# One operand from PSUM for the one-hots of the sums and half of the leaks

**Trace summary.** The page is one execution under the profiler, slowest core; times in us unless marked ns, Lnnn a source line. Parts: engine busy times, 40 slices in busy tenths (PEclk is TensorE's granted clock), DMA queues, the critical chain, the costliest instruction groups (busy, mean ns, idle before and its releaser), DMA issues. The chain is left out here.

```text
span 2270.5 us, 54349 instructions
## 1 busy us (share of the span) xinstructions
PE 1641.8 (72%) x14443; PEld 1312.6 (58%) x14444; DVE 1531.3 (67%) x3410; ACT 841.1 (37%) x1476; POOL 1439.7 (63%) x1698
## 2 busy tenths in 40 slices
PE   0553988888888888888884677777775566666678
PEld 0222766666666666666663666666664455555555
DVE  3984655555555555555552688888889888888842
ACT  0101443433344444433332566666664111111111
POOL 0001777777777777777776688888885765555500
PEclk9986999999999999999997899999998899999965
DMA  3212655555555555555552555555552655555521
GB/s 89 69 46 60 192 177 181 176 181 181 179 181 180 179 176 184 176 180 178 181 179 103 135 124 126 125 125 126 126 125 57 153 152 147 147 148 148 141 68 45
DMA packets 358180, 320.56 MB, mean 141 GB/s; under 512 B 35946, under 2 KB 304556, under 8 KB 358146
## 3 DMA queue, kind: packets, MB, share of 16 engines
q1 hardware_dynamic: 258290, 184.34, 30.9%
q0 software_dynamic: 37632, 105.65, 12.8%
q10 hardware_dynamic: 62224, 30.16, 5.2%
HBM read 204.39 MB, written 116.00 MB: 141 GB/s over the span
## 5 line engine op out<-in xcount | busy, mean ns | idle before, releaser
L824 POOL DMA_INDIRECT sorted_rows<-rows,place x784 | 783.8, 1000 | 248.8 <-issue 185.0
L929 PE MATMUL psum<-w_edge,feat_t 128*128 128x256 f32 x1568 | 477.4, 386 | 0.0
L874 ACT COPY rows<-psum 128x1024 f32<-128x1024 f32 x196 | 198.4, 1012 | 570.9 <-DMA sorted_rows<-rows,place 345.1
L935 PE MATMUL psum<-windows,dst_hot_t 128*128 128x256 bf16 x2352 | 395.3, 276 | 0.0
L1462 PE MATMUL psum<-wm,one_s 128*128 128x136 f32 x1792 | 267.2, 292 | 134.3 <-DVE one_s L1478 121.3
L1447 POOL TENSOR_TENSOR wm<-msg,wm 128x512 f32<-128x512 f32 x224 | 251.5, 1128 | 164.5 <-ACT wm L1426 164.5
L1154 POOL TENSOR_TENSOR hid<-hid,attn 128x512 f32<-128x512 f32 x224 | 284.5, 1270 | 90.3 <-DVE hid L1174 90.3
L1462 PEld LDWEIGHTS psum<-wm,one_s 128*128 128x128 f32 x1792 | 223.7, 191 | 177.7 <-issue 171.9
L935 PEld LDWEIGHTS psum<-windows,dst_hot_t 128*128 128x128 bf16 x2352 | 227.0, 97 | 127.8 <-issue 0.3
L990 DVE TENSOR_TENSOR place<-place_f,pad_off 128x4 int32<-128x4 f32 x196 | 33.0, 168 | 396.8 <-DMA sorted_rows<-rows,place 396.4
L1106 PE MATMUL psum<-node_a,one_t 128*128 x896 | 182.6, 221 | 123.6 <-ACT one_t L1126 123.5
(11 more groups left out here) (167 smaller groups left out, 2822.7 us busy)
## 6 DMA issues: line engine op xcount, KB each, us to landing
half<-sorted_rows SPq DMA_DIRECT2D x448, 132.0 KB, 2.6
feat<-in_edge_attr SPq DMA_DIRECT2D x195, 256.0 KB
msg<-sorted_rows ACTq DMA_DIRECT2D x224, 128.0 KB, 2.5
msg<-sorted_rows SPq DMA_DIRECT2D x224, 128.0 KB, 2.6
windows<-dst_table SPq DMA_DIRECT2D x196, 128.0 KB, 2.1
sorted_rows<-rows,place POOLq DMA_INDIRECT x784
dst_table<-bm_out SPq DMA_DIRECT2D x50, 128.0 KB, 1.7
out<-xs SPq DMA_DIRECT2D x4, 640.0 KB
```

What stands on the lines that cost most here:

```text
L824: nc.gpsimd.indirect_dma_start(out=t.rows[:, :], out_offset=bass.IndirectOffsetOnAxis(ap=place[:, u, j:j + 1], axis=0), in_=rows[:, u, j * ...
L874: nc.scalar.copy(rows_view(u), prod_view(u)).then_inc(rows_ready[u], 1)
L929: last = nc.tensor.matmul(to, feat_t[:, u % 2, j * P:(j + 1) * P], t.w_edge[:, :], start=True, stop=not near)
L935: last = nc.tensor.matmul(to, dst_hot_t[:, u % 2, j * P:(j + 1) * P], part, start=False, stop=k == 2)
```

**Timings so far.**

| | before |
|---|---|
| median of 3 runs, us | 2274.91 |
| the profiled execution's own time, us | 2272.36 |
| its span in the profile, us | 2270.5 |
| TensorE matmuls (PE) busy, us | 1641.8 (72%) |
| VectorE (DVE) busy, us | 1531.3 (67%) |
| GpSimd (POOL) busy, us | 1439.7 (63%) |
| ScalarE (ACT) busy, us | 841.1 (37%) |
| one-hot of the sums, VectorE, 224 times | 248.2 us, 1109 ns each |
| leak, VectorE, 224 times | 231.8 us, 1035 ns each |

**Reference program.**

```python
hidden = ni @ ni_w.T + ni_b + (nj @ nj_w.T + nj_b) + (edge_features @ e_w.T + e_b)
hidden = jnp.where(hidden >= 0, hidden, NEG_SLOPE * hidden)          # NEG_SLOPE = 0.2
hidden = hidden.reshape(E, HEADS, HEAD_DIM)
attn_logits = jnp.einsum('ehd,hd->eh', hidden, attn_proj)
seg_max = jax.ops.segment_max(attn_logits, src, num_segments=N_NODES)
ex = jnp.exp(attn_logits - seg_max[src])
denom = jax.ops.segment_sum(ex, src, num_segments=N_NODES)
attn_scores = ex / denom[src]
messages = jnp.concatenate([nj, edge_features], axis=-1) @ msg_w.T + msg_b
messages = messages.reshape(E, HEADS, HEAD_DIM) * attn_scores[..., None]
agg = jax.ops.segment_sum(messages, src, num_segments=N_NODES)
```

**Change tried.** In the sums, ScalarE copies the row of lane numbers (128 x 128, f32) once into a fifth bank of PSUM, and VectorE's one-hot reads it there instead of in SBUF; the sums of the groups rotate through four banks instead of eight, with the count of the semaphore `added` set to match. In the logits stage the leak of the even groups (`on_tensor`) reads its first operand in PSUM, where TensorE left it, and its second one in SBUF, where ScalarE copied it; TensorE's next use of that bank waits for the leak instead of the copy. The leaks of the odd groups are as they were.

```diff
--- before.py
+++ after.py
@@ -1095,7 +1095,7 @@
                 def hidden(i, u):
 
                     pe.wait_ge(one_t_ready[u], i + 1)
-                    wait_back(pe, evicted, i, u, 4)
+                    wait_back(pe, leaky if on_tensor(u) else evicted, i, u, 4)
                     buckets_now = bucket_of.of_group(i, u)
                     for j in range(J):
                         b = buckets_now[j // K]
@@ -1171,7 +1171,8 @@
 
                 def leak(i, u):
                     dve.wait_ge(evicted[u], i + 1)
-                    v.scalar_tensor_tensor(hid[:, u, :], hid[:, u, :], SLOPE, hid[:, u, :],
+                    v.scalar_tensor_tensor(hid[:, u, :], hid_ps[u] if on_tensor(u) else hid[:, u, :],
+                                           SLOPE, hid[:, u, :],
                                            ALU.mult, ALU.max).then_inc(leaky[u], 1)
 
                 def head_sums(i, u):
@@ -1404,8 +1405,11 @@
         loaded, one_ready, exp_ready, wm_ready, tile_summed = map(
             sems, ("msg_loaded", "one_s_ready", "exp_ready", "wm_ready", "tile_summed"))
         added = sem("added")
-
-        sum_ps = [t.psum[:, u, 0:Q * WM] for u in range(W)]
+        lane_ready = sem("lane_ready")
+        BANKS = 4
+        lane_ps = t.psum[:, BANKS, 0:P]
+
+        sum_ps = [t.psum[:, u % BANKS, 0:Q * WM] for u in range(W)]
 
         with nc.Block() as block:
             @block.sync
@@ -1428,6 +1432,7 @@
                         t.logits[:, ds((i * W + u) * J * H, J * H)].rearrange("p (j h) -> p j h", j=J),
                         ACT.Exp, bias=t.less_top[:, :]).then_inc(exp_ready[u], 1)
 
+                nc.scalar.copy(lane_ps, t.lane[:, :]).then_inc(lane_ready, 1)
                 rows_of = OfUnits(nc, act, "row_a", t.unit_row, pl.E)
 
                 def load(i, u):
@@ -1471,13 +1476,14 @@
             def _(dve):
                 v = nc.vector
 
-                v.memset(t.nodes_flat[:, :], 0.0).then_inc(added, Q * (W - 1))
+                dve.wait_ge(lane_ready, 1)
+                v.memset(t.nodes_flat[:, :], 0.0).then_inc(added, Q * (BANKS - 1))
 
                 def one_hot(i, u):
                     wait_used(dve, tile_summed[u], i)
                     v.tensor_tensor(one[:, u, :].rearrange("p (j n) -> p j n", j=J),
                                     over(t.rel[:, ds((i * W + u) * J, J)], P),
-                                    under(t.lane[:, :], J), ALU.is_equal).then_inc(one_ready[u], 1)
+                                    under(lane_ps, J), ALU.is_equal).then_inc(one_ready[u], 1)
 
                 bucket_of = OfUnits(nc, dve, "bucket_s", t.unit_bucket, pl.NT - 1)
 
@@ -1486,7 +1492,7 @@
                     for q, b in enumerate(bucket_of.of_group(i, u)):
                         unit = (i * W + u) * Q + q
                         acc = t.nodes_flat[:, ds(b * WM, WM)]
-                        dve.wait_ge(added, unit + Q * (W - 1))
+                        dve.wait_ge(added, unit + Q * (BANKS - 1))
                         v.tensor_tensor(acc, acc, sum_ps[u][:, q * WM:(q + 1) * WM],
                                         ALU.add).then_inc(added, 1)
```

**Predicted.** VectorE was taken to set the pace of the sums; 224 groups x (1.76 - 1.44) us saves 72 us from 2275 us, with nothing from the logits: 2203 us, range 2182 to 2232.

**After the run.** The kernel now needs 3.8% less time.

The changed kernel took 2188.25 us (median of four runs, 2187.54 to 2188.98), beside 2274.73 us for the kernel before in the same comparison: 86.5 us less, a ratio of 0.9621 with a 95% interval of 0.9604 to 0.9637. The profiled execution has a span of 2185.6 us, 84.9 us less than before.

A forecast was written before the change was run, and what follows sets the result against it.

The forecast's parts named there:

- VectorE sets the pace of the sums: In the sums: VectorE busy 88.67 of 100 us, three instructions a group, so 1.76 us a group.
- part of its time is standing still behind GpSimd: In the sums: one-hots recorded with 1.09 us would each last about 0.69 us once the wait is gone.
- an exclusive access to SBUF: In the sums: two large SBUF operands need it, one operand in PSUM doesn't; one-hot 1.09 us against 0.69 us.
- The period after the change: In the sums: a group would take 1.44 us in place of 1.76 us.
- The saving: In the sums: 224 x (1.76 - 1.44) = 72 us.
- The upper value: In the sums: 1.47 us from the free one-hot to the next, 2011.43 to 2012.90 us.
- The two reasons given for the upper value: In the sums: registers are loaded every second group, and TensorE's own work is 1.18 us a group.
- The four banks: In the sums: four in place of eight cost nothing, since VectorE adds group g-4 before the one-hot of group g.
- the copy of the lanes: Copy for the sums' one-hot: costs under 1 us, once.
- The leaks: In the logits: no gain; the changed even leak already takes 0.69 us, the odd one, 1.38 us, stays.
- The reason given, that VectorE isn't the limit in the logits: In the logits: VectorE waits for ScalarE's late copy, so it isn't the limit; nothing expected.
- The strongest way to a slower kernel: In the sums: PSUM lane read takes twice 0.69 us, 1.94 us a group, 2315 us; chance of slower 0.03.

**Why the prediction was right, and where a term was off.**

The main cause, outright: in the sums, VectorE's one-hot of 128 x 512 f32 with both operands in SBUF stood still until GpSimd's multiplication beside it had ended. It was recorded with 1109 ns where the work takes 0.69 us, and VectorE was the engine that set the stage's pace. With the lane numbers in PSUM the one-hot takes 681 ns beside the same multiplication, a group of 512 edges takes 1.36 us in place of 1.76 us by the count of VectorE's instructions in 100 us, and the kernel 2188.25 us in place of 2274.73 us.

Point by point:

- The forecast was that VectorE sets the pace of the sums and that part of its time is standing still behind GpSimd. This held, and it is shown from both sides: with only the sums' part of the change in place the kernel took 2188.36 us; with everything but the one operand's place it took 2279.12 us beside 2276.65 us for the kernel before, and its sums 388.4 us beside 388.3 us; and with all operands left in SBUF but GpSimd's multiplication cut to a sixteenth it took 2188.82 us, with a one-hot of 699 ns. The same cut beside a one-hot that reads PSUM left the sums at 303.7 us, as against 304.3 us, so GpSimd's own length cost nothing there.

- The forecast took the stand for an exclusive access to SBUF. The trace of the kernel before bears it out: in a stretch of 80 us all 39 one-hots that start inside a multiplication end 0.54 to 0.55 us after its end, whenever they began. With shared, slower work the end would have moved with the start. The Trainium skill says the same on its page SBUF — State Buffer (section "SBUF: two separate sides"): whichever starts first, a GpSimd operation that reads SBUF or a VectorE operation with two SBUF inputs, has a shared pair of ports for its whole length, and the other waits. The trace agrees, with its constant 0.54 to 0.55 us.

- The period after the change was taken as 1.44 us, near the upper of two values, 1.25 and 1.47 us. This is the term that was off. From the first to the last of 224 one-hots the sums now take 304.3 us, 304.3 / 223 = 1.365 us a group, before 388.3 / 223 = 1.741 us. The saving was put at 72 us and is 224 x (1.741 - 1.365) = 84 us; the spans of the two profiled executions differ by 84.9 us. The upper value came from the one free one-hot that was looked at (2011.43 us in the trace before), with an idle 0.34 us ahead of it for no wait that the profile shows. I took the step behind it for an ordinary step free of GpSimd. It is the step behind the turn of the loop: the turn comes once in eight groups, and is there after the change too, with GpSimd out of the way, at 1961.21 us, again with 0.34 us and again with 1.46 us to the next one-hot. The eight steps of one turn after the change (1950.26 to 1961.21 us) are 1.46 us behind the turn, 1.31 us in the mean of the next six, and 1.66 us into the next turn, 1.37 us over all. So a turn adds to two steps in eight, and the other six lie near the lower value. The two reasons given for the upper value don't reach so far: with the registers loaded every second group the mean of the six is 1.31 us, and TensorE's own work is 86.92 / 220 x 3 = 1.19 us a group.

- The four banks were expected to cost nothing, and the copy of the lanes under 1 us. Both held: the sums take 304.3 us with four banks, and took 304.9 us with eight when GpSimd's multiplication was cut in the kernel before; the copy takes 0.27 us, and the clearing of the accumulators, which waits for the copy, starts after 4.76 us of idle time where it was 4.41 us.

- The leaks were expected to bring nothing, since the changed ones never stood still. This held: the kernel before with the even leaks alone changed had a ratio of 0.9993 (0.9984 to 1.0003). The reason given, that VectorE isn't the limit in the logits, is shown by the changed kernel with the odd leaks too reading PSUM: all leaks took 0.69 us, 79 us less on VectorE, and the time was 2186.09 us, 2 us less than the change. There the waits of ScalarE for TensorE and of TensorE for ScalarE stayed at 110 and 91 us in a stretch of 350 us. That these two, with the load of bucket registers that shows as "issue", form the chain that sets the stage is read from the trace and not shown; no run tried to shorten it.

- The strongest way to a slower kernel was that a PSUM read of the repeated lanes would take twice the time. It didn't come: the one-hot takes 681 ns with the lanes in PSUM, and 699 ns with them in SBUF when GpSimd's multiplication is cut.

**What to carry to other kernels.**

A VectorE operation that is recorded longer than its twin elsewhere in the same trace is worth laying beside GpSimd's rows: if it ends at a constant distance after GpSimd's operation, wherever it began, it was standing still; here one operand moved to PSUM freed it. Only the operations that do stand still count, and only in a stage whose pace VectorE sets; here one of the two parts of the change moved operations that were never held, and freeing those that were held in the same stage only turned a stand into a wait for another engine. When a period is read from a timeline, take it over a whole turn of the loop, not from the one interval that looks undisturbed.

**What the runs showed of the hardware beyond that.**

The stand goes both ways. When GpSimd's multiplication was cut to 128 x 32 beside a one-hot with two SBUF operands, it had a mean of 508 ns; beside a one-hot that reads PSUM it had 267 ns. Of the 224 beside the SBUF one-hot 109 took over 0.4 us, and each of these ended 0.12 to 0.13 us after the end of a one-hot. In the logits GpSimd's subtraction of 128 x 4 had a mean of 411 ns, and with all leaks reading PSUM 200 ns. The additions into the accumulators, whose one operand is in PSUM, and the sums by head, which read one operand, show no such stand: they had a mean of 290 and 675 ns before the change and 294 and 674 ns after it. The faster sums also moved more data in the same time, 192 GB/s in place of 148 GB/s from 1900 to 2000 us, and the messages landed 3.3 us after their issue in place of 2.5 and 2.6 us; GpSimd, which reads them, waited for them for 0.2 us in the whole stage.
